# Moving the query products and the first score pairs at the border between projection and attention

**Profile.** The page is one execution under the profiler, slowest core; times in us unless marked ns, Lnnn a source line. Parts: engine busy times, 40 slices in busy tenths (PEclk is TensorE's granted clock), DMA queues, the critical chain, the costliest instruction groups (busy, mean ns, idle before and its releaser), DMA issues.

```text
span 2533.4 us, 37371 instructions
## 1 busy us (share of the span) xinstructions
PE 2482.2 (98%) x13125; PEld 1836.8 (73%) x13125; DVE 1599.2 (63%) x2963; ACT 1708.4 (67%) x3829; POOL 408.6 (16%) x565
## 2 busy tenths in 40 slices
PE   8999999999999997999999999999999999999998
PEld 7999999999999984456666666666656566666655
DVE  4131111211112237899999999999989999999983
ACT  3132212212112227999999999999999999999994
POOL 0000000000000002322232232231231221321310
PEclk9999999999999998999999999999999999999999
DMA  9473323323334255567676677666676776776661
GB/s 239 128 243 129 119 103 106 136 98 124 107 122 155 93 129 122 97 147 147 124 156 143 124 154 143 130 149 139 137 140 125 153 147 121 159 143 124 152 133 48
DMA packets 287618, 341.25 MB, mean 135 GB/s; under 512 B 89406, under 2 KB 181694, under 8 KB 287430
## 3 DMA queue, kind: packets, MB, share of 16 engines
q1 hardware_dynamic: 234032, 275.93, 48.9%
q10 hardware_dynamic: 53398, 62.93, 7.7%
HBM read 186.71 MB, written 83.89 MB: 107 GB/s over the span
## 4 chain that ended last, share of the span: by engine, by line
PE 56%; ACT 3%; DMA 1%; issue 1%; DVE 1%; SPq 0%; DVEq 0%
PE s_ps L419 12%; PE om_ps L453 12%; PE st_ps L439 11%; PE om_ps L471 10%; PE om_ps L494 10%; ACT s_ps L589 1%; ACT probs L581 1%; DMA out<-in_xT 1%; DMA qpack<-lse_t 1%; PE s_ps L508 0%; ACT small L597 0%; PE s_ps L439 0%; SPq L276 0%; DVE sums L668 0%; DVE negmax L645 0%
## 5 line engine op out<-in xcount | busy, mean ns | idle before, releaser
L589 ACT ACTIVATE s_ps<-s_ps,negmax 128x427 f32<-128x427 f32 x1280 | 762.3, 601 | 11.8 <-DVE small L654 10.6
L645 DVE TENSOR_REDUCE negmax<-s_ps 128x2 f32<-128x854 f32 x640 | 667.3, 1043 | 91.7 <-PE s_ps L419 82.3
L581 ACT ACTIVATE probs<-st_ps 128x1024 f32<-128x1024 f32 x632 | 654.8, 1036 | 46.9 <-PE st_ps L439 43.5
L1278 PE MATMUL s_ps<-w_split,ctx_split 128*128 128x320 f32 (+2 forms) x3072 | 453.7, 309 | 2.1 <-DVE w_split L1174 2.1
L1278 PEld LDWEIGHTS s_ps<-w_split,ctx_split 128*128 128x128 f32 (+2 forms) x3072 | 451.2, 186 | 3.3 <-DVE w_split L1174 2.4
L419 PE MATMUL s_ps<-kpack,qpack 96*128 96x512 f32 x1280 | 435.9, 422 | 15.2 <-ACT s_ps L589 14.5
L1258 PE MATMUL st_ps<-ctx_split,w_split 128*128 128x428 f32 (+2 forms) x2280 | 429.5, 348 | 4.9 <-DVE ctx_split L1174 4.5
L439 PE MATMUL st_ps<-qpack,kpack 104*128 104x512 f32 x1264 | 411.7, 407 | 17.1 <-ACT probs L581 10.5
L1258 PEld LDWEIGHTS st_ps<-ctx_split,w_split 128*128 128x128 f32 x2280 | 410.2, 189 | 20.6 <-DVE ctx_split L1174 4.9
L419 PEld LDWEIGHTS s_ps<-kpack,qpack 96*128 96x128 f32 x1280 | 215.6, 191 | 268.4 <-ACT s_ps L589 225.3
L385 POOL TENSOR_TENSOR small<-small,negmax 128x616 f32<-128x616 f32 x160 | 196.4, 1227 | 1114.2 <-DVE negmax L662 1114.2
(11 more groups left out here) (69 smaller groups left out, 1482.1 us busy)
## 6 DMA issues: line engine op xcount, KB each, us to landing
qpack<-q_out SPq DMA_DIRECT2D x240, 256.0 KB, 5.7
kpack<-kT SPq DMA_DIRECT2D x240, 256.0 KB, 5.1
kT<-k_out ACTq DMA_DIRECT2D x160, 217.5 KB, 2.2
ctx_split_raw<-in_ctxT SPq DMA_DIRECT2D x128, 214.0 KB, 4.3
xs_raw<-in_xT SPq DMA_DIRECT2D x85, 256.0 KB, 5.6
out<-in_xT SPq DMA_DIRECT2D x75, 256.0 KB, 6.0
out_yT<-out SPq DMA_DIRECT2D x75, 256.0 KB, 3.4
v_ip_rows<-v_out ACTq DMA_DIRECT2D x48, 320.0 KB
```

The source lines that it names most:

```text
L581: nc.scalar.activation(probs[:, at:at + 2, :], transposed(u, duo), ACT.Exp).then_inc(p_done, 1)
L589: last = nc.scalar.activation(s_ps[:, n % 2, z, SMALL:TOK], s_ps[:, n % 2, z, SMALL:TOK], ACT.Exp, bias=negmax[:, r, IP, j, t:t + 1], accu ...
L645: nc.vector.tensor_reduce(negmax[:, r, IP, j, t0:t0 + 2], s_ps[:, n % 2, :, SMALL:TOK], AX_X, ALU.max, negate=True).then_inc(s_max, 1)
L1278: last = nc.tensor.matmul(v_ps[0:rows, v0 % 2, half, 0:CH // 2], c[run % 2][:, px, q, a:a + rows], w[W[name][0]][:, pw, q, half * (CH // 2 ...
```

**Starting point.**

- time, median of 3 runs (us): 2533.94 (2528.02 to 2534.6)
- profiled execution, its own time / span (us): 2535.46 / 2533.4
- busy: TensorE, ScalarE, VectorE: 98%, 67%, 63%
- the attention's first matmul starts at (us): 972.95

**Computes.**

```python
q = _heads(hidden_states @ to_q_w)                  # 20 heads of 32
h_txt = _sdpa(q, _heads(ehs_txt @ to_k_w), _heads(ehs_txt @ to_v_w))                # 77 tokens
h_obj = _sdpa(q, _heads(ehs_obj @ to_k_object_w), _heads(ehs_obj @ to_v_object_w))  # 4
h_oth = _sdpa(q, _heads(ehs_oth @ to_k_others_w), _heads(ehs_oth @ to_v_others_w))  # 4
h_ip = _sdpa(q, _heads(ehs_ip @ to_k_ip_w), _heads(ehs_ip @ to_v_ip_w))             # 427
out = _merge(h_txt) + _merge(h_obj) + _merge(h_oth) + _merge(h_ip)
out = out @ to_out_w + to_out_b + hidden_states
```

**Change tried.** Unit 2's queries move out of the values into the key stage, before key block 2, each third followed by a pair; from there on four pairs stand in each key block. ScalarE does the exponentials of pairs 3 to 6 ahead of the copy of key block 2 and so on (seven pairs behind block 1, then four a block), VectorE likewise with the maxima, and GpSimd's subtractions move up a block. Unit 3's queries come after the last pair of the first block; their copy (`keep_queries`) is VectorE's first operation in the attention, and SyncE packs them there. Bias and output weights are loaded after the first slot, and VectorE waits for the bias at the first output.

```diff
 first_values (SyncE)
-            pack_queries(3)
             pack_lse(0)
 rest (SyncE)
+            pack_queries(FIRST - 1)
             pack_keys(FIRST - 1)
-            sp.dma_start(bias[:, :], d["bias"]).then_inc(const_in, 16)
-            for c in range(QC):
-                sp.dma_start(wo_raw[:, c, :], d["wo"][c * P:(c + 1) * P, :]).then_inc(wo_in[c], 16)
             for m in range(FIRST, UNITS + Y_LAG):
                 slot(m)
+                if m == FIRST:
+                    sp.dma_start(bias[:, :], d["bias"]).then_inc(const_in, 16)
+                    for c in range(QC):
+                        sp.dma_start(wo_raw[:, c, :], d["wo"][c * P:(c + 1) * P, :]).then_inc(wo_in[c], 16)
 add_output (VectorE)
+            if w == 0:
+                dve.wait_ge(const_in, 16)
             dve.wait_ge(y_done, w + 1)
 rest (VectorE)
-            dve.wait_ge(const_in, 16)
+            keep_queries(FIRST - 1)
 project_context
-        FIRST_S = {(m, q): n for n, (m, q) in enumerate([(1, 5), (1, 7), (2, 1), (2, 3), (2, 5), (2, 7), (3, 1), (3, 3), (3, 5), (3, 7)])}
-        FIRST_Q = tuple(range(len(FIRST_S), len(FIRST_S) + 3))
-        FIRST_S.update({(QC - 1, 2 * z + 1): FIRST_Q[-1] + 1 + z for z in range(4)})
-        FIRST_LAST = FIRST_Q[-1] + 5
-        FIRST_EXP = {("k", RUNS - 1, 1): (0, 3), ("k", RUNS - 1, 2): (3, 7), ("k", RUNS - 1, 3): (7, 14),
-                     ("k", RUNS - 1, 4): (14, 18)}
-        FIRST_MAX = {("k", RUNS - 1, 0): (0, 1), ("k", RUNS - 1, 1): (1, 5), ("k", RUNS - 1, 2): (5, 9),
-                     ("k", RUNS - 1, 3): (9, 16), ("k", RUNS - 1, 4): (16, 18)}
-        FIRST_LESS = {2: ((0, 0), (0, 1)), 3: ((1, 0),), 4: ((1, 1),)}
+        FIRST_S = {(1, 5): 0, (1, 7): 1}
+        FIRST_Q = (2, 3, 4)
+        FIRST_S.update({(m, 2 * z + 1): 4 * m - 3 + z for m in (2, 3, 4) for z in range(4)})
+        FIRST_LAST = 17
+        FIRST_EXP = {("k", RUNS - 1, 1): (0, 7), ("k", RUNS - 1, 2): (7, 11), ("k", RUNS - 1, 3): (11, 15),
+                     ("k", RUNS - 1, 4): (15, 18)}
+        FIRST_MAX = {("k", RUNS - 1, 0): (0, 1), ("k", RUNS - 1, 1): (1, 8), ("k", RUNS - 1, 2): (8, 12),
+                     ("k", RUNS - 1, 3): (12, 16), ("k", RUNS - 1, 4): (16, 18)}
+        FIRST_LESS = {1: (0, 0), 2: (0, 1), 3: (1, 0), 4: (1, 1)}
 VectorE
-                    for u in range(FIRST - 1):
+                    for u in range(2):
                         first.keep_queries(u)
...
                         if n == FIRST_Q[-1]:
-                            first.keep_queries(FIRST - 1)
+                            first.keep_queries(2)
 GpSimd
-                        for u, h in FIRST_LESS.get(m, ()):
-                            first.less_max(u, h)
+                        if m in FIRST_LESS:
+                            first.less_max(*FIRST_LESS[m])
 TensorE
-                    if (a, b) == (RUNS - 1, QC - 1):
+                    if (a, b) == (RUNS - 1, 2):
                         for z, n in enumerate(FIRST_Q):
-                            first.queries(FIRST - 1, range(z * PRODUCTS // len(FIRST_Q), (z + 1) * PRODUCTS // len(FIRST_Q)))
+                            first.queries(2, range(z * PRODUCTS // len(FIRST_Q), (z + 1) * PRODUCTS // len(FIRST_Q)))
                             first_scores(n)
...
-                        first.queries(b, range(PRODUCTS))
+                        if b < 2:
+                            first.queries(b, range(PRODUCTS))
...
             first_scores(FIRST_LAST)
+            first.queries(FIRST - 1, range(PRODUCTS))
```

**Estimate beforehand.** TensorE bounds the kernel until the value tiles end, then a TensorE, VectorE and ScalarE loop. Terms 3.6 + 2.3 + 1 + 1 = 7.9 us, about 1 more if the clock stays full: 2525 us, range 2518 to 2531.

**After the run.** Run time stayed within half a per cent, down by 0.39%.

The changed kernel takes 2522.03 us (median of 12 runs, 2514.52 to 2532.59) against 2532.28 us of the kernel before (12 runs, 2527.39 to 2541.49). The ratio is 0.9961 with a 95% interval of 0.9943 to 0.9978, which is 5.6 to 14.4 us faster.

What follows compares the result with a forecast made beforehand.

Steps and rivals of the forecast that it cites:

- Unit 2's queries out of the values: Value stage, where TensorE stands in no wait: moving unit 2's query products out takes 3.61 us off.
- The waits behind the key copies: Key stage, first pair after key blocks 2 and 3: two 2.32 us waits should go; half counted, 2.3 us.
- slow products: Key stage, five query products after the second wait: 2.33 us where the next five take 1.31; 1 us counted.
- Unit 3's queries under the wait at the end of the stage: After the last pair: 15 products, some 3.6 us, fit under TensorE's 4.90 us wait and cost nothing.
- The bias: Attention start: VectorE's bias wait ended at 978.48, its scores at 977.3, so removal is worth about 1 us, not 9.
- Another 1 us from a full clock at the end of the stage: Before the key stage's end: unit 3's products may leave TensorE at full clock, about 1 us beyond the sum.
- The way to slower: Attention start: weights delay unit 4's first pair, unit 3's slow products outlast the stage; 2542 us; slower given 0.04.

**Why the prediction came out, and where its steps missed.**

The forecast was 2525 us, and 2522.03 was measured. The main cause, in one sentence: the query products of unit 2 left a stretch that TensorE bounds (the value tiles) for one that the loop of TensorE, VectorE and ScalarE bounds (the key stage, from the first score pair to the last), and in that loop the exponentials were taken out from behind the key copies. With the queries alone put back the kernel took 0.9980 of the time before, with one pair's exponentials alone put back behind each copy 0.9978, with both put back 0.9999; the change itself takes 0.9958, run again in the same set as the first two. From the first query product to the attention's first matmul that is 82.1, 83.4, 88.7 and 78.5 us, and 87.7 in the kernel before.

- **Unit 2's queries out of the values, forecast 3.6 us: right.** The stretch from the first query product to the first pair fell from 39.62 to 36.18 us, 3.4 us, and came back to 39.62 with them put back. The forecast took the row's 3.61 us, but the next product started 3.45 us after the row did (909.68 against 906.23). In the key stage they cost nothing: it takes 36.53 us with them and 36.72 without, when TensorE waits more there and its granted clock is 0.91 and not 1.00. This is what the Trainium skill, Perfetto Trace Analysis, section "Optimization Strategy", describes: where the most contended engine changes between regimes, interleaving the regimes can help. The trace agrees: the same 15 products cost 3.4 us among the values and nothing among the pairs.
- **The waits behind the key copies, forecast 2.3 us, and 1 us for slow products: right mechanism, wrong size.** The key stage fell by 5.4 us (41.93 to 36.53; 4.6 in the first trace of the change), and putting one pair's exponentials back behind each copy cost 4.6 of it. The forecast counted half of two waits of 2.32 us, those of the first pair after key blocks 2 and 3, and that half was about right: 4.6 us went and 2.5 came back as waits of 1.44, 0.46 and 0.61 us at other pairs; the first of them is at the pair before the end of key block 2, whose buffer ScalarE freed late as it waited for VectorE, which had unit 2's query copy there. The slow products are right too: five products behind the second wait took 2.33 us before, and the six that stand there now take 1.34. What the forecast left out stands at the end of the same stage. The 2.41 us after key block 4 are a wait behind a copy too; at the pair ahead of it TensorE waited 1.86 us, and there VectorE had unit 3's query copy at 957.42 us (in the two runs without that copy in the key stage, but with the exponentials back behind the key copies, the wait was 1.03 and 0.93). These two and a last wait of 0.40 us (4.67 together) became 1.07 and 1.55.
- **Unit 3's queries under the wait at the end of the stage, forecast as free: right.** From the last pair to the attention it took 6.12 us before and 5.76 to 5.81 after, with 3.6 us of products in it. They gain nothing that the runs show: with the two other parts undone the time is that of the kernel before.
- **The bias, forecast 1 us and not the 9.1 of its row: a gain of 9 us is not there, one of 1 us is not shown.** VectorE's first maximum now starts on its scores and not on a transfer, but with the other parts undone the late bias leaves 0.9999 [0.9986, 1.0012]. From the attention's first matmul to the end of unit 0 it took 24.43 us before and 23.63 and 24.19 after, less than it differs between traces at different granted clocks (below).
- **Another 1 us from a full clock at the end of the stage: this step failed.** In the change's two traces TensorE ran unit 3's products at full speed (granted clock 1.00 between last pair and attention, 0.50 before), but in the attention's first 24 us the clock was 0.79 and 0.72, against 0.70 before. It was higher in the three traces in which these products had run slowly: 0.86, 0.93 and 1.00, behind products of 4.96, 5.20 and 5.17 us. The waits there between scores and probabilities (1.11 us before the second pair of transposed scores) were still in place.
- **The way to slower, weights beside unit 4's query copy and slow products of unit 3: both exist, and they do not set the time.** The wait for the copy appeared in one of five traces with the weights late, where unit 1 took 25.1 us and not 20; loading the weights at the attention's start, as the kernel before does, made it no faster (0.9966 against 0.9958). Unit 3's products ran slowly in three of six traces (4.96 to 5.20 us and not 3.6), and did not outlast the stage, but only 0.32 to 0.33 us of TensorE's wait were left.

That the total came so close is in part luck. The sum of the terms, 7.9 us and 1 for the clock, holds 2 us that no run shows (bias and clock), and the key stage gave 2.1 us more than was counted for it (5.4 against 3.3): two errors that cancel. Of the 3 us between forecast and measurement 1.7 are the kernel before, 2533.94 us in the three runs that the forecast started from and 2532.28 in twelve.

The lead at the attention's start is 8.4 and 9.2 us in the two traces of the change. The medians in the set of the second differ by 9.2 us, and the ratio of 0.9958 puts the gain at 10.6 us (interval 7.6 to 13.4).

**What to carry to other kernels.**

At a border between two stages ask of each which engine bounds it, and put an engine's work where that engine waits: 15 matmuls cost 3.4 us in one place and nothing 20 us later. In an in-order queue look at what stands ahead of the instruction that a loop waits for; here one pair's exponentials ahead of or behind a copy of 0.53 us, which itself waits for a key block's last products, decided over waits of 2.3 to 2.5 us per block. Count all waits of that kind up to the end of the stage, and take a long wait in a row (9.1 us for the bias) only as far as the next thing that the same instruction needs.

**What the runs showed of the hardware.**

In most traces the same work took longer at a lower granted clock, by more than some parts of the change are worth. The first 24 us of the attention in the trace of the change run again, and with both parts undone (stretch, length, busy time and instructions of PE, PEld, DVE, ACT, POOL, granted clock, DMA share, GB/s):

```profile
961.01:985.01 24.00, 21.72 (x78) 10.61 (x79) 15.56 (x30) 18.17 (x39) 6.19 (x7) 0.72 0.59 114
```

```profile
973.42:997.42 24.00, 20.53 (x95) 10.04 (x95) 18.88 (x35) 21.20 (x46) 9.28 (x11) 1.00 0.74 145
```

At a clock of 1.00 unit 0 ended 20.9 us after the attention's first matmul, at 0.72 24.2 us after it; in the other traces it took 22.9 us at 0.93 and 23.6 to 24.4 at 0.86 to 0.70. One took 25.8 us at 0.72, so the clock is not all of it. The Trainium skill, TensorE: Matmul & The Clock Gate, section "What's actually happening", has two clock levels, 1.2 and 2.4 GHz; the rows agree, as most pairs take 0.62 to 0.74 us or 1.05 to 1.22.

From unit 5 to unit 75 a unit takes 19.1 to 19.3 us in all seven traces but for single ones: four in the trace of the kernel before (19.4 to 22.7 us), one at most in each of the others (19.4 to 21.1). Before unit 5, and already in the start of the first query product (881.63 to 885.87, 4.2 us of spread over the seven traces), they differ more: of the 13.7 us between the spans of the change's two traces 3.4 stand at the first query product and 8.0 in units 1 to 4. Twelve runs of the changed kernel lie up to 18 us apart (2514.52 to 2532.59), and two traces alone would have told 2.9 us where the medians tell 10.
